# A graph layer's adjacency loads: two halves asked early where it was one, and two rounds loaded in whole row tiles

### What does this kernel compute?

```python
def reference(x, adj, t):                  # x 8192x64, adj 8192x8192, float32
    h = jnp.maximum(_layernorm(x, axis=-1), 0.0)
    Ax = adj @ h
    outer = 0.01 * jnp.sum(h * Ax, axis=1, keepdims=True)
    return x + (1.0 - 0.1 * h - outer)
```

### Which lines change?

In rounds 1 and 2 the halves asked for early become: round 1, unit 0: two halves, then one; round 1, unit 1: one half, then two (as before); round 2, unit 0: two halves, then one; round 2, unit 1: the unit as a whole. ScalarE waits for these early parts at the same places. Round 12 is asked for by whole row tiles, as round 13 was (`WR = 2`), and the loop of VectorE over units ends one round earlier; a second loop runs over rounds 12 and 13.

```diff
--- before.py
+++ after.py
@@ -29,8 +29,9 @@
 
     UNITS = [(0, 3), (3, 3), (6, 2)]
 
-    LATE = [(i, n) for i in (1, 2) for n in (0, 1)]
-    MR = NI - 3
+    LATE = {(1, 0): 2, (1, 1): 1, (2, 0): 2}
+    WR = 2
+    MR = NI - 2 - WR
     BANK = 512
     BANKS = 8
 
@@ -144,19 +145,19 @@
 
                 sp.wait_ge(gram_used, (b * RB + i - 1) * RP + halves * (NP // 2))
 
-            def load_late(b, i, n):
+            def load_late(b, i, n, early):
                 begin, halves = UNITS[n]
-                halves_used(b, i, begin + 1)
-                c = begin * HC
-                sp.dma_start(adj_rows[:, c:c + HC],
-                             adj_v[b, :, i * SLOTS * N + c:i * SLOTS * N + c + HC]).then_inc(early_loaded[b * RB + i, n], 16)
+                halves_used(b, i, begin + early)
+                c, end = begin * HC, (begin + early) * HC
+                sp.dma_start(adj_rows[:, c:end],
+                             adj_v[b, :, i * SLOTS * N + c:i * SLOTS * N + end]).then_inc(early_loaded[b * RB + i, n], 16)
                 halves_used(b, i, begin + halves)
-                load(b, i, n, 1)
-
-            def load_round(b, i):
-                for n, (begin, halves) in enumerate(UNITS):
-                    halves_used(b, i, begin + halves)
-                    load(b, i, n)
+                load(b, i, n, early)
+
+            def load_unit(b, i, n):
+                begin, halves = UNITS[n]
+                halves_used(b, i, begin + halves)
+                load(b, i, n)
 
 
             for q in range(NQ):
@@ -164,21 +165,23 @@
                 sp.dma_start(base[:, q * QB:end, :], x_v[:, q * QB:end, :]).then_inc(x_loaded[q], 16)
             for n in range(len(UNITS)):
                 load(0, 0, n)
-            for b, i in ((0, 1), (1, 0)):
-                load_late(b, i, 0)
-                load_late(b, i, 1)
-                halves_used(b, i, 2 * SLOTS)
-                load(b, i, 2)
-            load_round(1, 1)
-            with sp.Fori(2, NB - 2) as b:
+            for g in range(1, 4):
+                for n in range(len(UNITS)):
+                    if (g, n) in LATE:
+                        load_late(g // RB, g % RB, n, LATE[g, n])
+                    else:
+                        load_unit(g // RB, g % RB, n)
+            with sp.Fori(2, MR // RB) as b:
                 for i in range(RB):
-                    load_round(b, i)
-            load_round(NB - 2, 0)
-
-            for k in range(SLOTS):
-                halves_used(NB - 2, 1, 2 * k + 2)
-                sp.dma_start(adj_rows[:, k * N:(k + 1) * N],
-                             adj_v[NB - 2, :, (SLOTS + k) * N:(SLOTS + k + 1) * N]).then_inc(row_loaded[k], 16)
+                    for n in range(len(UNITS)):
+                        load_unit(b, i, n)
+
+            for g in range(MR, MR + WR):
+                b, i = g // RB, g % RB
+                for k in range(SLOTS):
+                    halves_used(b, i, 2 * k + 2)
+                    c = (i * SLOTS + k) * N
+                    sp.dma_start(adj_rows[:, k * N:(k + 1) * N], adj_v[b, :, c:c + N]).then_inc(row_loaded[k], 16)
             for r in range(R):
                 k = r % SLOTS
                 halves_used(NB - 1, r // SLOTS, 2 * k + 2)
@@ -297,12 +300,13 @@
                 for k in range(SLOTS):
                     sum_row_tile(i, k)
 
-            for k in range(SLOTS):
-                dve.wait_ge(row_loaded[k], 16)
-                for u in range(NP):
-                    dve.wait_ge(gram_ready, MR * RP + (k * NP + u + 1))
-                    c, w = piece_columns(u)
-                    sum_columns(k, c, w, partial[:, MR * SLOTS + k, u:u + 1]).then_inc(gram_used, 1)
+            with dve.Fori(0, WR) as i:
+                for k in range(SLOTS):
+                    dve.wait_ge(row_loaded[k], i * 16 + 16)
+                    for u in range(NP):
+                        dve.wait_ge(gram_ready, i * RP + (MR * RP + k * NP + u + 1))
+                        c, w = piece_columns(u)
+                        sum_columns(k, c, w, partial[:, i * SLOTS + (MR * SLOTS + k), u:u + 1]).then_inc(gram_used, 1)
 
             def piece_landed(k, c):
 
@@ -458,7 +462,7 @@
                 act.wait_ge(gram_ready, b * (R * NP) + (r - 1) * NP)
                 lay_weights(b, r)
 
-            def early_half(i, k):
+            def early_part(i, k):
 
                 for n, (begin, _) in enumerate(UNITS):
                     if (i, n) in LATE and begin // 2 == k:
@@ -468,14 +472,14 @@
                 if r == 1:
                     act.wait_ge(base_ready, 1)
                 else:
-                    early_half(1, r - SLOTS)
+                    early_part(1, r - SLOTS)
                     next_weights(0, r)
                 if r >= 2:
                     finish(0, r - 2)
             act.wait_ge(base_ready, NQ)
             with act.Fori(1, NB) as b:
                 for r in range(R):
-                    early_half(2, r)
+                    early_part(2, r)
                     next_weights(b, r)
                     if r < 2:
                         finish(b - 1, r + R - 2)
```

### What did one profiled run look like?

The page is one execution under the profiler, slowest core; times in us unless marked ns, Lnnn a source line. Parts: engine busy times, 40 slices in busy tenths (PEclk is TensorE's granted clock), DMA queues, the critical chain, the costliest instruction groups (busy, mean ns, idle before and its releaser), DMA issues.

```text
span 639.0 us, 7220 instructions
## 1 busy us (share of the span) xinstructions
PE 555.6 (87%) x2112; PEld 380.4 (60%) x2112; DVE 606.8 (95%) x810; ACT 141.1 (22%) x409; POOL 14.5 (2%) x14
## 2 busy tenths in 40 slices
PE   0689999999988899888998888889888899999996
PEld 0566666666655566565666656566555666666664
DVE  7989999999999899898998989899898999999998
ACT  3442212221221122121221221221211221222121
POOL 0070000000000000000000000000000000000000
PEclk9799999999999999999998999989999999999999
DMA  9999999999999999999999999999999999999998
GB/s 371 443 409 406 438 443 429 437 431 416 449 434 419 443 420 433 447 437 425 434 438 425 438 437 426 437 418 441 437 429 431 420 441 439 415 426 428 432 425 324
DMA packets 11845, 272.68 MB, mean 427 GB/s; under 512 B 1472, under 2 KB 1600, under 8 KB 3776
## 3 DMA queue, kind: packets, MB, share of 16 engines
q1 hardware_dynamic: 11120, 271.78, 99.1%
q10 hardware_dynamic: 720, 0.85, 0.4%
HBM read 270.53 MB, written 2.10 MB: 427 GB/s over the span
## 4 chain that ended last, share of the span: by engine, by line
PE 39%; DMA 36%; DVE 17%; issue 6%; DVEq 1%; ACT 0%; SPq 0%
PE gram L335 38%; DMA adj_rows<-adj 36%; DVE adj_rows L282 14%; PE gram L347 1%; DVE total L228 1%; DVEq L282 1%; DVE h L229 1%; DVE squares L234 1%; DMA base<-x 1%; DVE h L251 0%; ACT hT L411 0%; DVE hilo L261 0%; DVEq L291 0%; DVE hilo L260 0%; SPq L140 0%
## 5 line engine op out<-in xcount | busy, mean ns | idle before, releaser
L282 DVE SCALAR_TENSOR_TENSOR adj_rows<-adj_rows,gram 128x1536 f32<-128x1536 f32 (+1 forms) x384 | 577.2, 1573 | 24.5 <-PE gram L335 14.4
L335 PE MATMUL gram<-hT,weights 128*128 128x512 f32 x2048 | 544.7, 410 | 56.1 <-DVE adj_rows L282 53.1
L335 PEld LDWEIGHTS gram<-hT,weights 128*128 128x128 f32 x2048 | 370.6, 190 | 229.0 <-DVE adj_rows L282 157.5
L415 ACT CAST weights<-hT 128x128 fp32r (+1 forms) x64 | 27.5, 430 | 344.6 <-PE gram L335 330.7
L447 ACT ACTIVATE unread<-partial 128x6 f32 (+1 forms) x63 | 13.1, 208 | 113.2 <-DVE adj_rows L282 113.1
L282 DVE DVE_READ_ACCUMULATOR adj_rows<-adj_rows,gram (+1 forms) x384 | 32.1, 83 | 0.0
L347 PE MATMUL gram<-ident,hilo 128*128 128x128 f32 x64 | 11.8, 350 | 22.0 <-DVE hilo L261 21.4
L417 ACT CAST weights<-hT 64x128 fp32r (+1 forms) x64 | 28.4, 444 | 0.7
L416 ACT CAST weights<-hT 64x128 fp32r (+1 forms) x64 | 28.4, 444 | 0.7
L347 PEld LDWEIGHTS gram<-ident,hilo 128*128 128x128 f32 x64 | 9.8, 182 | 24.0 <-issue 19.0
L451 ACT ACTIVATE base<-base,outer (+1 forms) x63 | 22.0, 349 | 7.2
(11 more groups left out here) (19 smaller groups left out, 6.2 us busy)
## 6 DMA issues: line engine op xcount, KB each, us to landing
adj_rows<-adj SPq DMA_DIRECT2D x22, 6144.0 KB, 24.8
adj_rows<-adj SPq DMA_DIRECT2D x21, 4096.0 KB, 25.1
adj_rows<-adj SPq DMA_DIRECT2D x18, 2048.0 KB, 25.4
out<-base SPq DMA_DIRECT2D x1, 1792.0 KB, 31.1
adj_rows<-adj SPq DMA_DIRECT2D x1, 1536.0 KB, 26.2
adj_rows<-adj SPq DMA_DIRECT2D x1, 1280.0 KB, 28.9
base<-x SPq DMA_DIRECT2D x3, 256.0 KB, 3.9
base<-x ACTq DMA_DIRECT2D x3, 256.0 KB, 4.2
```

The lines of the kernel that those rows point to most:

```text
L282: return nc.vector.scalar_tensor_tensor(out=a, in0=a, scalar=-R_CONST, in1=products, op0=ALU.mult, op1=ALU.mult, accum_out=accum)
L335: ins = nc.tensor.matmul(out_j, weights[:, k % 2, s, :], hT[:, c + j:c + j + BANK], start=(s == 0), stop=(s == 1))
L415: nc.scalar.copy(weights[:, r % 2, 0, :], rows[:, b, r, :])
```

### How long did it take before?

| what | before |
| --- | --- |
| median of 3 runs | 640.08 us (639.33 to 640.75) |
| the profiled execution's own time, and its span | 640.86 us, 639.0 us |
| VectorE busy in the span | 606.8 us (95%) |
| TensorE matmuls busy | 555.6 us (87%) |
| transferred | 272.68 MB, mean 427 GB/s |
| chain that ended last | PE 39%, DMA 36%, DVE 17%, issue 6% |

### What happened to the run time?

About level: a run takes 0.14% more time than it did.

The median of 21 runs is 640.63 us (640.12 to 641.94) with the change and 639.77 us for the kernel before in the same comparison (one of its 21 runs took 2773.18 us, the others 639.30 to 640.75); the ratio is 1.0014, with a 95% interval of 1.0008 to 1.0020. So the change costs about 0.9 us.

The account below looks back on a forecast made before the run. Transfers were taken to bound the kernel nearly everywhere, with VectorE waiting for adjacency loads. About +0.8 us for the early asks, less at most 0.2 us for rounds 12 and 13, gave 640.6 us, range 638.7 to 642.2.

Parts of the forecast that it names:

- The early asks: Rounds 1 and 2: asks with too little lead let the transfer queue run dry, about +0.8 us in sum, all on the path.
- once near 46 us: Round 1's new first ask, for two halves at about 45.4 us, has 0.9 us of lead and should lose about 1 us.
- once near 100 us: Round 2: all of unit 1 is asked for at 99.38 us, the queue ends near 100.5, so another 0.4 us is lost.
- 1.8 us of lead: How far ahead of the transfer queue's end an ask seems to need to come, so that no time is lost.
- one gap of 0.6 us near 51 us: Kernel before: the ask at 49.97 us came 1.2 us ahead of the queue's end, losing about 0.6 us; the change closes this.
- the sum of the gaps: Losses near 46 and 100 us, with the gap at 51 us closed, sum to about +0.8 us, all on the path.
- a long gap of the queue is paid at the end: Start of the kernel: a moment in which the transfer queue runs dry early is paid for at the end.
- Rounds 12 and 13: Smaller loads spare VectorE its waits in round 12, but the last load lands no sooner; at most 0.2 us comes back.

### Why the prediction's number was right and its reason wrong

**The main cause.** The kernel became 0.14% slower (640.63 against 639.77 us, ratio 1.0014, 1.0008 to 1.0020) through the part with the row tiles and VectorE's second loop: that part alone took 640.76 us against 639.72 us, ratio 1.0016, and the early asks alone 639.91 us, ratio 1.0004 (0.9995 to 1.0013). What in that part costs the time is, by all that was run, its longer program, through the 8 KB packets of code that are fetched while the adjacency is on its way. With no change of loads or waits, 44, 84 or 128 small memsets put where VectorE waits for x, each bringing one packet more, cost 1.0012, 1.0014 and 1.0013; and 512 memsets of GpSimd, which had nothing left to do, cost 1.0014 while VectorE's program stayed as it was. The memsets did not hold VectorE up by themselves: its first sum began at 34.1 to 35.1 us with them and at 34.1 to 35.0 us without.

**How a code packet reaches the end of the kernel.** The traces record when each of a load's sixteen parts landed; a part is taken here to be what one transfer engine brought. In all eleven traces VectorE's sum near 623 us starts 0.02 or 0.03 us after the last part of its load landed, and the kernel's last sum follows 12.36 us after that landing. So the end goes by the slowest of the sixteen.

In the packet records a code packet of 8 KB took 0.32 us, and the packet of adjacency behind it 1.27 us where its neighbours took 0.61 us, about 1 us together. The landings agree: at each of the fourteen code packets from 500 to 625 us in the eleven traces one part fell back by 0.96 to 0.99 us, and the fifteen others kept their places to within 0.03 us. The end is later only as far as that part becomes the last, or is the last already. Before the change, the packet at 559 us set back a part from 0.57 to 1.53 us behind the first, while the last stood at 2.7 us: nothing was lost. With the row tiles alone, the packets at 506 and 611 us took a part from 0.92 to 1.91 and then to 2.88 us, which made it the last. With 128 memsets the packet at 557 us, which the kernel before has too, met the last part itself, 1.96 us behind and 2.96 us after it. So the packet that costs the time need not be the additional one; that VectorE's packets meet the same engine each time, and each more packet leaves it further behind, is read from these landings and not shown by a run of its own.

The Trainium skill, in "Runtime: NRT & Kernel Launch", section "Instruction fetch mechanics", says that each sequencer fetches its code through a DMA queue of its own, in blocks of 16 KiB, at a cost that is "mostly hidden". The trace agrees that code comes on another queue than the data; VectorE's and GpSimd's packets both stand under q14, so it does not show one for each. Where the page has 16 KiB, it shows packets of 8 KB, one for each 128 instructions of GpSimd; and the cost is not hidden from a kernel that waits for its transfers.

**The early asks, step by step.** The prediction said that each early ask comes too late by a little, once near 46 us (1 us lost) and once near 100 us (0.4 us; by its own 1.8 us of lead it would have been 0.7), against one gap of 0.6 us near 51 us before, and summed that to +0.8 us. The first place was right: from 40 to 50 us the rate was 383 to 411 GB/s in the four traces with two halves asked first, and 419 to 432 in the six with one. But the gap of 0.6 us that it set against this belongs to one trace: from 50 to 60 us that execution of before moved 405 GB/s, and the five others with the same early asks 418 to 459. And the sizes at the end were wrong: the early asks alone cost 0.2 us (not told apart from none), and with the early half of round 2 given back, the rest of the change kept, the time stayed at 640.75 us. The step that failed is the sum of the gaps: it was taken from mean rates of one trace over 10 to 16 us and an inferred 1.8 us of lead, each uncertain by as much as the terms themselves, while the end follows the slowest engine. By the landings, the last part lost 0.0 to 0.7 us at the gap near 46 us in the four traces with two halves asked first, and 0.0 to 1.8 us at the gap near 51 us in the six with one; the 1.8 us are those of the profiled execution of before, which took 640.86 us, a microsecond over its median, and so was a poor yardstick. That a long gap of the queue is paid at the end is right: with no early asks at all the rate from 40 to 50 us was 265 GB/s, and the time 643.21 us against 639.72 us.

**Rounds 12 and 13.** The prediction gave this part a gain of at most 0.2 us, since the last load lands when it lands. The waits of round 12 went as forecast: VectorE no longer stops there and stops in round 13 and at the last loads instead, with nearly the same idle time in all (24.0 against 24.5 us). But the step priced only loads and waits. It left out that the second loop's register additions and waits lengthen VectorE's program, and so put at nothing the code that has to be fetched among the loads. The sign of the part came out wrong: +1.0 us alone instead of 0 to -0.2 us.

**That the number was right is luck.** The forecast was 640.6 us and the time 640.63 us. But it started from 640.08 us, the median of three runs, where the kernel before took 639.77 us in the comparison: it forecast a rise of 0.5 us, and 0.9 us was measured. And it reached that rise by two wrong terms, +0.8 us for the asks and -0.2 us for the row tiles, where the runs of each part alone gave about +0.2 us (not told apart from none) and +1.0 us.

**What stays open.** Four more packets of GpSimd's code cost no more than one of VectorE's, where 2 to 4 us had been expected. In that trace the last part lost 1.1 us in all while five code packets were fetched between 53 and 74 us, so they did not all add up on it; the records don't say which transfer engine served a packet, and why they fell so is not known. And no kernel had the row tiles of round 12 without the fourth code packet, so a small share of the tiles themselves is not excluded.

### What carries over to other kernels?

In a kernel that waits for its transfers nearly all the time, count what else uses the transfer engines, the engines' own code too: look at the instruction queue's packets in the stretch where the transfers run, before and after. Here a second loop or a few dozen instructions more of VectorE, or 512 of a GpSimd that was idle, cost 0.6 to 1.0 us of 640. Where many engines bring one load, ask what the slowest of them loses: a mean rate does not say. When the difference is a thousandth of the time, one pair of profiles can point the other way than the medians do; let runs of each half of the change decide.

### What had not been expected of the hardware

GpSimd paused for 0.98 to 1.25 us after every 128 instructions, with an 8 KB packet on q14 near each pause. Each code packet from 500 us on set one of the sixteen parts of the loads back by about 1.0 us, and a part that had fallen back stayed back: in the kernel before the last part landed 2.7 us behind the first from 65 us to the last loads. Code for what stands after a loop seems to be fetched ahead of need: with 44 memsets a packet came at 74.2 us, just after the first pass of VectorE's loop had ended, and no other until 611.5 us, though the loop was left near 527 us; that this packet held the code behind the loop is read from its time, since the records don't name what a packet holds. With 44, 84 or 128 small memsets of VectorE more, a kernel of 639.6 to 639.8 us took 0.6 to 0.9 us more.
